# Queries and keys projected straight into the transposed layout, scores in 32-row tiles

**Profile.** One profiled execution on the slowest core, in us unless ns is written; L12 is line 12 of the kernel. 1 busy time (PEld: TensorE's weight loads), 2 busy tenths in 40 slices (PEclk: granted clock), 3 DMA queues, 4 the chain that ended last, 5 costly groups with the idle time before them and its releaser, 6 DMA issues. The chain is left out here.

```text
span 1060.9 us, 27790 instructions; the slowest of 8 cores (1053.2 to 1060.9 us)
## 1 busy us (share of the span) xinstructions
PE 963.7 (91%) x9750; PEld 869.6 (82%) x9750; DVE 752.4 (71%) x2617; ACT 708.6 (67%) x2018; POOL 643.6 (61%) x623
## 2 busy tenths in 40 slices
PE   4789999998888999999999999899999999668997
PEld 3678888898876788989888988889899999567886
DVE  2597888876356887787688768767876765379664
ACT  2668888887236687778777868787687753265530
POOL 1455656554166987776798678577866731446442
PEclk9689999999879999999999999999999999889999
DMA  6004332211141222232243323431222132522100
GB/s 154 23 23 78 109 103 70 71 42 32 40 120 56 82 80 68 61 87 84 72 120 86 106 83 89 131 89 53 81 81 81 36 93 84 171 81 79 51 1 20
DMA packets 92429, 81.43 MB, mean 77 GB/s; under 512 B 10306, under 2 KB 85124, under 8 KB 91524
## 3 DMA queue, kind: packets, MB, share of 16 engines
q1 hardware_dynamic: 82404, 73.15, 24.0%
q10 hardware_dynamic: 9504, 5.44, 2.0%
q0 software_dynamic: 384, 1.05, 0.3%
HBM read 52.66 MB, written 14.42 MB: 63 GB/s over the span
## 5 line engine op out<-in xcount | busy, mean ns | idle before, releaser
L1395 POOL TENSOR_TENSOR b_sb_probs<-b_sb_probs,b_sb_r_sum 128x384 f32<-128x384 f32 x128 | 107.4, 865 | 100.1 <-DVE b_sb_r_sum L1675 99.9
L1502 ACT ACTIVATE b_sb_probs<-b_sb_probs,b_sb_neg_top 128x192 f32<-128x192 f32 x256 | 113.1, 443 | 6.0 <-DVE b_sb_neg_top L1644 5.6
L589 ACT ACTIVATE a_probs<-a_probs,a_neg_top 128x128 f32<-128x128 f32 x256 | 99.0, 395 | 5.5 <-DVE a_neg_top L735 5.4
L61 PE MATMUL psum<-b_sb_fT_lo,b_sb_w_hi 128*128 128x256 f32 x352 | 101.2, 288 | 0.0
L63 PE MATMUL psum<-b_sb_fT_hi,b_sb_w_hi 128*128 128x256 f32 x352 | 98.4, 280 | 0.0
L62 PE MATMUL psum<-b_sb_fT_hi,b_sb_w_lo 128*128 128x256 f32 x352 | 98.3, 279 | 0.0
L496 POOL TENSOR_TENSOR a_probs<-a_probs,a_r_sum 128x512 f32<-128x512 f32 x64 | 65.3, 1042 | 52.6 <-DVE a_r_sum L759 50.1
L61 PE MATMUL psum<-b_sb_w_lo,b_sb_hT_hi 128*128 128x512 f32 x192 | 84.2, 438 | 5.0 <-DVE b_sb_qk_sin L1626 4.1
L62 PE MATMUL psum<-b_sb_w_hi,b_sb_hT_lo 128*128 128x512 f32 x192 | 76.8, 400 | 0.5 <-issue 0.5
L63 PE MATMUL psum<-b_sb_w_hi,b_sb_hT_hi 128*128 128x512 f32 x192 | 77.1, 402 | 0.0
L1644 DVE CUSTOM_DVE_ANT_0 b_sb_probs<-psum,b_sb_mask 128x192 f32<-128x192 f32 x256 | 73.4, 351 | 4.5 <-PE psum L1865 4.5
(11 more groups left out here) (325 smaller groups left out, 3651.3 us busy)
## 6 DMA issues: line engine op xcount, KB each, us to landing
Y<-b_sb_y SPq DMA_DIRECT2D x64, 128.0 KB, 2.1
b_sb_kT<-b_sb_kT SPq DMA_DIRECT2D x31, 256.0 KB, 3.5
b_sb_rope_in<-b_rope SPq DMA_DIRECT2D x16, 256.0 KB, 3.4
b_sb_res<-Y SPq DMA_DIRECT2D x32, 128.0 KB, 2.8
b_sb_v_far<-b_sb_v_own SPq DMA_DIRECT2D x64, 64.0 KB, 2.1
b_sb_x_f<-Y SPq DMA_DIRECT2D x64, 64.0 KB, 2.1
b_sb_res_f<-Y SPq DMA_DIRECT2D x32, 128.0 KB, 3.1
b_sb_h_in<-Y ACTq DMA_DIRECT2D x60, 64.0 KB, 2.1
```

The lines of the kernel that those rows point to most:

```text
L61: pe.matmul(out, w_hi, x_lo, start=first, stop=False)
L589: ins = act.activation(probs[b][:, h, :], probs[b][:, h, :], ACT.Exp, bias=neg_top[b][:, h:h + 1], scale=-1.0, accum_out=row_sum[b][:, h:h ...
L1395: pool.tensor_tensor(p, p, r, ALU.mult)\
L1502: ins = act.activation(probs[b][:, n // 2, :, n % 2, :], probs[b][:, n // 2, :, n % 2, :], ACT.Exp, bias=neg_top[b][:, n:n + 1], scale=-1. ...
```

**Old kernel.**

| | us |
|---|---|
| time, median of 3 | 1069.7 (1064.37 to 1070.44) |
| the profiled execution's span, slowest core | 1060.9 |
| spans of the 8 cores | 1053.2 to 1060.9 |

**Reference program.**

```python
h = shift_token(x)                       # second half of the features from the token before
q, k, v = jnp.split(h @ wqkv, 3, axis=-1)        # then to heads
q = l2norm(q) * qs
k = l2norm(k) * ksc
q = q * cos * scale + rotate_half(q) * sin * scale
k = k * cos / scale + rotate_half(k) * sin / scale
o = local_attention(q, k, v)             # 128 queries see their window and the one before
x = x + o @ wo
h = shift_token(x)
h = (h - mu) / jnp.sqrt(var + 1e-05) * lg + lb
h = h @ w1 + b1
a, g = jnp.split(h, 2, axis=-1)
x = x + (a * jax.nn.gelu(g)) @ w2 + b2
```

**Change tried.**

- The weights' columns are reordered, so that TensorE takes the weights as the stationary side and the tokens of both tiles as the moving side, and writes queries and keys with features on partitions and 256 tokens in the free axis: four jobs a step (`m` 0 and 1, of q and k). Partitions are four heads of 32 features; `a` is the half of the head. TensorE's transposes and ScalarE's copies of `qT` and `kT` go.
- The norm is now a sum over partitions. GpSimd adds the squares of the two halves, VectorE transposes in 32x32 blocks and sums; the inverse norm is spread back with another transpose.
- The rotation is four `scalar_tensor_tensor` on VectorE, which also carry the scale of queries and keys; GpSimd's pass that scaled the rotation table goes.
- The scores are sums of two products over 32 rows, with four row groups and two column groups of the array.
- The shift biases of both layers are computed in the first phase by 22 `tensor_tensor_reduce` of 256 elements on VectorE, from a transposed copy of `w1`; both sets of matmuls go.
- The first phase loads its first rows of x before the constants; every engine's order in the first and the second phase is a new one, the filler matmuls (`FILL_A`, `FILL_B`) are as they were.

```diff
-                    ins = product3(pe, ring.out(t, (job, b), B_INNER), hT_hi[b][:, c, :], hT_lo[b][:, c, :],
-                                   w_hi[:, c, part], w_lo[:, c, part], c == 0, c == KC - 1)
+                for a in range(2):
+                    col = n * B_INNER + (2 * m + a) * P
+                    for c in range(KC):
+                        ins = product3(pe, ring.out(t, (job, m), 512)[:, a * 256:a * 256 + 256], w_hi[:, c, col:col + P],
+                                       w_lo[:, c, col:col + P], hT_hi[:, c, :], hT_lo[:, c, :], c == 0, c == KC - 1)
...
-            def turn_qk(t, b):
-                    for i in range(pairs):
-                        ins = pe.transpose(ring.out(t, (job, b), 512)[:, i * P:(i + 1) * P],
-                                           qk_cos[b][:, n, 2 * i:2 * i + 2, :].rearrange("p h d -> p (h d)"), ident[:])
...
+                for r in range(2):
+                    for a in range(2):
+                        for half, to in ((0, HIGH), (1, LOW)):
+                            first = b * P + B_HALF * half
+                            for i in range(4):
+                                at = slice(B_QUAD * i, B_QUAD * i + B_QUAD)
+                                ins = pe.matmul(ring.out(t, (f"s{i}", b), 512)[to, r * B_SPAN:(r + 1) * B_SPAN],
+                                                qT[at, r, a, first:first + B_HALF], kT[at, r, a, first:first + B_SPAN],
+                                                start=(a == 0), stop=(a == 1))
...
+            def halves(t, m, n):          # GpSimd
+                pool.wait_ge(sq_ready[n][m], t + 1)
+                pool.tensor_tensor(qk_cos[n][m][:, 0, :], qk_sin[n][m][:, 0, :], qk_sin[n][m][:, 1, :], ALU.add)
...
+            def finish(t, m, n):          # GpSimd
+                pool.wait_ge(spread_ready[n][m], t + 1)
+                if t > 0:
+                    ring.wait_full(pool, t - 1, ("s3", 1))
+                    if n == 1:
+                        pool.wait_ge(k_moved, 16 * t)
+                to = kT[:, m, :, P:] if n else qT[:, m, :, :]
+                pool.tensor_tensor(to, qk_cos[n][m][:], qk_sin[n][m][:, 0:1, :].broadcast_to([P, 2, 2 * P]), ALU.mult)
...
+            def spin(t, m, n, job):       # VectorE
+                dve.wait_ge(half_ready[n][m], t + 1)
+                turned = own.mark(dve.transpose(blocks[:], qk_cos[n][m][:, 0, :]))
...
+                scaled(qk_cos[n][m][:, 1, :], 1, scale[1], cos)
+                own.after(turned)
+                summed = own.mark(dve.tensor_reduce(squares[n][m][:], blocks[:].rearrange("p (j d) -> p j d", d=B_QUAD), AX.X, ALU.add))
+                scaled(qk_cos[n][m][:, 0, :], 0, scale[0], cos)
+                own.after(summed)
+                dve.tensor_scalar(squares[n][m][:], squares[n][m][:], 1e-24, None, ALU.max)
+                scaled(qk_sin[n][m][:, 0, :], 1, minus, sin)
+                ring.read(t, scaled(qk_sin[n][m][:, 1, :], 0, scale[0], sin), (job, m))
+
+            def spread(t, m, n):          # VectorE
+                dve.transpose(qk_sin[n][m][:, 0, :].rearrange("p (j d) -> p j d", d=B_QUAD),
+                              r_norm[n][m][:, :, None].broadcast_to([P, B_HEADS, B_QUAD]))
...
+                for n in part:            # first phase, VectorE
+                    dve.tensor_tensor_reduce(out=w1_turned[:, n, :], in0=w1_turned[:, n, :], in1=shift_b[:, layer, :], scale=1.0, scalar=0.0,
+                                             op0=ALU.mult, op1=ALU.add, accum_out=raw["b1"][:, layer, n:n + 1])
...
-            def bias(t, _):               # TensorE, second phase; the like of it at the end of the first goes too
-                    for n in range(n_in):
-                        for c in range(KC):
-                            ins = pe.matmul(ring.out(t, ("bias", 0), n_in)[:, n:n + 1], w1_early[:, c, n * P:(n + 1) * P],
-                                            gb_next[:, 1, c:c + 1], start=(c == 0), stop=(c == KC - 1))
```

More of the change, by code:

```diff
@@ L98, in __init__ @@
         self.place = {use: (n % len(banks), n // len(banks)) for n, use in enumerate(uses)}
+        self.turn = {use: n for n, use in enumerate(uses)}
     def out(self, t, job, cols):
@@ L121, in wait_last_full, with wait_all_full, is_first @@
             self.wait_full(eng, t - 1, job)
+    def wait_all_full(self, eng, uses):
+        self.wait_full(eng, *max(uses, key=lambda use: self.turn[use]))
+    def is_first(self, t, job, other):
+        return self.turn[t, job] < self.turn[t, other]
     def wait_last_drained(self, eng, t, job):
@@ L216 @@
[L216 to L231, removed]
+    "pe": [("turn_f", 0, 1), ("turn_p", 0, 2), ("down", 1, 0), ("turn_p2", 0, 2), ("setup_a", 0, 65), ("project", 0,
+          3), ("values", 0, 2), ("up", 0, 1), ("turn_h", 1, 3), ("turn_p", 1, 2), ("up", 1, 1), ("turn_qk", 0, 3),
+          ("up", 2, 1), ("turn_p2", 1, 2), ("up", 3, 1), ("scores", 0, 3), ("values", 1, 2), ("project", 1, 3),
+          ("out", 0, 2), ("out", 1, 2), ("down", 0, 1), ("setup_f", 0, 3), ("turn_qk", 1, 3), ("scores", 1, 3),
+          ("turn_h", 0, 4)],
@@ L401, in load_r @@
                 raw_half(t, 0)
-                for n, of in (("gb", "b2_gb"), ("b1", "b2_b1")):
-                    if t == 5:
-                        sp.dma_start(raw[n][:], io[of][0]).then_inc(raw_in, 16)
+                if t == 5:
+                    sp.dma_start(raw["gb"][:], io["b2_gb"][0]).then_inc(raw_in, 16)
+                if t == 1:
+                    sp.dma_start(shift_b[:], io["b2_shift"].partition_broadcast(P)).then_inc(shift_in, 16)
+                    sp.dma_start(b1_next[:], io["b2_b1"]).then_inc(shift_in, 16)
+                if t in SHIFT_LOADS:
+                    layer = SHIFT_LOADS.index(t)
+                    if layer > 0:
+                        sp.wait_ge(shift_done, layer * B_IN)
+                    sp.dma_start(w1_turned[:], io["b2_w1T"][layer]).then_inc(turned_in, 16)
                 if t > 0:
@@ L627, in gelu @@
                 if m == 0:
-                    ring.wait_last_full(act, t, ("y", 1))
+                    if t > 0:
+                        ring.wait_all_full(act, [(t - 1, ("y", b)) for b in both])
                     if t == 0:
@@ L837, in moments_y, with shift @@
                 dve.tensor_scalar(var_y[:], mv_y[:, :, 1], EPS, None, ALU.add).then_inc(var_y_ready, 1)
+            def shift(t, _):
+                if t not in SHIFT_PARTS:
+                    return
+                layer, part = SHIFT_PARTS[t]
+                dve.wait_ge(shift_in, 32)
+                dve.wait_ge(turned_in, 16 * layer + 16)
+                for n in part:
+                    dve.tensor_tensor_reduce(out=w1_turned[:, n, :], in0=w1_turned[:, n, :], in1=shift_b[:, layer, :], scale=1.0, scalar=0.0,
+                                             op0=ALU.mult, op1=ALU.add, accum_out=raw["b1"][:, layer, n:n + 1]).then_inc(shift_done, 1)
+                if t == max(SHIFT_PARTS):
+                    dve.wait_ge(shift_done, B_LAYERS * B_IN)
+                    dve.tensor_tensor(raw["b1"][:], raw["b1"][:], b1_next[:], ALU.add).then_inc(shift_added, 1)
+                    dve.wait_ge(shift_added, 1)
             def finish(t, _):
@@ L1175, in layer_b @@
                 "values": ["o0", "o1"], "out": ["wo"]}
-        jobs.update(turn_f=["f"], up=["w"], down=["y"], bias=["bias"])
+        jobs.update(turn_f=["f"], up=["w"], down=["y"])
         ring = Ring(sem, psum, f"{name}_ring", range(8), [(t, (job, b)) for stage, t, b in turns(order["pe"], steps)
-                                                          if stage in jobs and (stage != "bias" or t == 0)
-                                                          for job in jobs[stage]])
-        consts_ready, rope_loaded, rope_ready = (sem(f"{name}_{n}") for n in ("consts_ready", "rope_loaded", "rope_ready"))
+                                                          if stage in jobs for job in jobs[stage]])
@@ L1186, in layer_b @@
-        k_moved, v_moved, k_ready = (each(n) for n in ("k_moved", "v_moved", "k_ready"))
+        sq_ready, half_ready, squares_ready, r_ready, spread_ready, rotated, qk_ready = (
+            [each(f"{n}_{of}") for of in "qk"] for n in (
+                "sq_ready", "half_ready", "squares_ready", "r_ready", "spread_ready", "rotated", "qk_ready"))
+        k_moved, v_moved = sem(f"{name}_k_moved"), each("v_moved")
+        projected = [(job, m) for job in "qk" for m in both]
         p_ready, stored = (each(n) for n in ("p_ready", "stored"))
@@ L1279, in load_r, with kmove @@
                 sp.dma_start(res_f[:, b, :], tile_rows(io["Y1"], t, b)).then_inc(r_loaded[b], 16)
-            def kmove(t, b):
-                to_t, to = after_tile(t, b)
-                if to_t == steps:
+            def kmove(t, _):
+                if t + 1 == steps:
                     return
-                ring.wait_drained(sp, t, ("kT", b))
-                for job in ("s2", "s3"):
```

(101 more changed lines are left out.)

406 lines of the change are left out of this document (179 added, 227 removed).

**Outcome.** Change in run time: +4.0%.

The changed kernel took 1121.8 us at the median of 4 runs, before it 1070.1 us in the same session; the ratio is 1.0395, with a 95% interval of 1.0318 to 1.0471. It is slower by about 4%. In two of its four executions the cores of one die ran at a lower granted clock and took longer; the ratio leaves these out. The execution with the profile took 1107.6 us on its slowest core, 46.7 us more than the 1060.9 us of before.

The account below looks back on a forecast made before the run. TensorE was taken to set the second phase's pace. Savings of 0.8 us a step for 16 steps (13 us), some 7 for the bias and 2 for earlier first loads made 22 us: 1048 us, range 1020 to 1084.

Parts of the forecast that it names:

- 31 us in a step that TensorE could do in 33: Second phase: VectorE's work grows by 4 us on 27 a step, to 31, still under TensorE's 33.
- each step become 0.8 us shorter: Second phase: of 1.7 us saved a step, 0.8 remains after waits; over 16 steps 13 us.
- VectorE's own added work: Second phase, queries and keys: 3.5 in place of 2.5 us a job, four times a step, 4 us more.
- TensorE's saving: Second phase: transposes of queries and keys go, about 2.2 us a step, counted as 1.7 for overlap.
- The strongest way to the other side: Second-phase scores: 32-row tiles run four at a time, 3 us a step dearer, about 1090 us; slower by over 1%: 0.21.
- The 7 us counted for the bias matmuls: Second layer's shift-bias matmuls, 8.3 us and 3.2 us of idle time, go once; some 7 us won.
- counted as 2 us won: First phase: the earlier first loads save 2 us.

**Why the forecast of 1048 us was wrong.**

**The main cause.** The change took work off TensorE, which set the pace, and put 3.8 us a step more on VectorE; VectorE instructions that it did not touch, or kept in another form, were besides held by GpSimd's for 3.9 us a step more. So VectorE became the engine that sets the pace. This is best seen in three steps of the second layer that run alike (35.2 us each before, 36.6 after, on all eight cores): VectorE's busy time went from 26.4 to 33.4 us a step, for 2.9 us more it stood for ScalarE's exponentials, and TensorE's waits, 2.1 us a step, all ended with a VectorE instruction. With the two full GpSimd passes over queries and keys cut to a quarter of their columns, and every VectorE instruction kept, the kernel took 0.996 of the time before (0.994 to 0.998) in place of 1.04: these steps fell to 33.9 us, and the start of the second phase came back too (76.6 us to the first normalisation in place of 93.1; 79.1 before). With the norm's VectorE instructions made short in place of that, the steps came back (34.8 us) but the start did not (93.7 us), and the time was 1.0185.

**"31 us in a step that TensorE could do in 33": the step that failed.** The forecast gave VectorE 31 us of work a step and GpSimd 27, and from there let each step become 0.8 us shorter. It added up each engine's own durations and left out what the two do to each other; VectorE was busy 33.4 us of an alike step, and the step became 1.4 us longer (1.8 in the mean of all). GpSimd's own sum was nearly right (28.4 us). The trace of the kernel after shows the waiting; the timeline of VectorE and GpSimd, start and duration in us:

```profile
499.92 1.29 POOL L1394 TENSOR_TENSOR b_sb_q_cos<-b_sb_q_cos,b_sb_q_sin 128x512 f32<-128x512 f32 x1
...
499.95 2.72 DVE L1751 TENSOR_SCALAR b_sb_xn<-b_sb_x_f,b_sb_mv,b_sb_rstd 128x256 f32<-128x256 f32 x2
...
501.17 1.35 POOL L1404 TENSOR_TENSOR b_sb_kT<-b_sb_k_cos,b_sb_k_sin 128x512 f32<-128x512 f32 x1
```

The two `xn` instructions start at 499.95 us. GpSimd's two instructions run from 499.92 to 501.21 and from 501.17 to 502.52, and the pair of `xn`, 0.40 us each where nothing is beside them, ends at 502.67, after 2.72 us: each waited out one GpSimd instruction. The Trainium skill, "SBUF — State Buffer", section "Who interferes with whom", says that VectorE and GpSimd share a pair of ports and that whoever comes second stands for the whole instruction, where VectorE's one is a `tensor_scalar` in a two-port mode or has two inputs in SBUF. This timeline agrees, with 2.72 us for the two instructions. The same section of the Trainium skill says that on this chip a `tensor_reduce` never contends. The trace agrees: the sum took 0.404 us, and 0.405 with GpSimd's passes short. Not every GpSimd instruction holds: beside the one that raises 128x8 elements to a power, 1.65 us long, `xn` took 0.37 to 0.41 us (28 times with the norm's instructions short), so here the measurement is narrower than the rule. In the three alike steps the stretched instructions are `xn` (0.40 to 1.40 us in the mean), the low part of the middle product `mid_lo` (0.56 to 0.78) and the clamp of the squares (0.31 to 0.35 for keys and 0.71 for queries). By their counts, two, five and four a step, these are 2.0 + 1.1 + 0.9, in all 3.9 us a step of waiting on VectorE more than before.

**VectorE's own added work: right.** The forecast was 3.5 in place of 2.5 us a job. Without the stretched clamp the instructions measured 0.43 + 0.40 + 2 x 0.46 + 2 x 0.47 + 0.43 = 3.1 in place of 2.2 us, 3.8 us a step. With the 3.9 us of waiting that makes 7.7 us; VectorE's busy time grew by 7.0 (26.4 to 33.4), as neighbouring records overlap by some 0.08 us and there are 12 more of them a step. In its fixed order VectorE also stood 2.9 us a step for the exponentials: with 33.4 us busy that leaves 0.3 of 36.6.

**TensorE's saving: about right, but only in the alike steps.** It was put at 1.7 us a step. In the alike steps TensorE was busy 35.0 of 35.2 us before and 33.3 of 33.9 us with GpSimd's passes short, where it set the pace again, although a tile's scores became dearer (43.0 us over 24 tiles, 1.79 us a tile, in place of 1.55). With the norm short these steps took 34.8 us. So with free neighbours the saving reaches the step, 1.3 us of it in the first of these versions. Over the whole phase the mean step gained only 0.1 to 0.2 us (34.05 and 33.95 in place of 34.15 us), as the six steps around the change of layer took 222.8 us with GpSimd's passes short and 219.2 before. In the kernel after they took 233.8; what they wait for there is not known.

**The strongest way to the other side: right side, wrong reason.** The prediction's rival, a time of about 1090 us, had the 32-row score pieces cost 1.5 us more a tile. They cost 0.24. With half of all score products left out the kernel still took 1.0345 of the time before.

**The start of the second phase: not foreseen.** The forecast gave no time to the filling of the second phase, from its first load to its first normalisation. It took 14 us more. Score tiles now wait for all four jobs of queries and keys, of both tiles, and the last pass of each is GpSimd's; TensorE stood 15.6 us at once for the one that writes `qT`. The 7 us counted for the bias matmuls went under here.

**The first phase: counted as 2 us won, lost 7 to 8.** The earlier loads do start the work 4 us sooner (the first statistics at 16.8 in place of 21.1 us), but the second phase's first load came at 299.2 in place of 291.1 us (medians of the eight cores: 296.2 and 289.5). With the new first phase in front of the old second phase the kernel took 1.010 of the time before (1.007 to 1.013), and with VectorE's 22 sums for the shift biases left out of the full change it took 1.0398, no less than with them. What is left is mainly the first phase's new order, under which VectorE's normalisations take longer (0.99 in place of 0.41 us for the one that writes `y_out`); that was argued from the traces and not tried by itself.

**What stays open.** Added work and waiting were not told apart in full. Moving `xn` to ScalarE, with nothing left out, took 2.5 us a step off VectorE, but only 0.9 us off the mean step (35.03 us), and the kernel took 1.0303 of the time before (1.0279 to 1.0326); the rest turned up as idle time before other VectorE instructions. The shortening of GpSimd's passes takes away both VectorE's waits and GpSimd's lateness, so the parts of these two in the 1.95 us that it took off the mean step (35.91 to 33.95) are not known. The steps around the change of layer, over half of the loss between the first and the last normalisation, were not taken apart, and the old orders of the first phase were not tried by themselves.

**What to carry to other kernels.**

When work moves off the engine that sets the pace, add up the engines that get it with what they wait for, not only with their durations: an instruction on VectorE with two inputs in SBUF, or a `tensor_scalar` there, was seen here to take its own time plus up to a whole GpSimd `tensor_tensor` on large operands when one is running, so look for a spread between the shortest and the mean duration of one group. The same order list can hide or show this: `xn` took 0.39 or 1.28 us by which GpSimd instruction ran beside it. And look at the fill, the alike steps and the change of layer each by itself: a new dependence on a slow engine costs in the fill even where the steps have room, and a mean step of 34.15 and 33.95 us hid steps of 35.2 and 33.9.

**What the runs showed of the hardware.**

- A VectorE instruction was held for a whole GpSimd instruction: a pair of normalisations took 2.72 us in place of 0.80. The longest hold came beside the split of the next layer's weights on GpSimd, which ends at 740.69 us in the kernel after; a low part of the middle product, 0.42 us where nothing was beside it, took 2.88 (timeline, start and duration):

```profile
737.23 3.46 POOL L1464 TENSOR_TENSOR b_sb_w_lo<-b_w_next,b_sb_w_hi 128x1536 fp32r<-128x1536 f32 x1
...
738.09 2.88 DVE L1774 TENSOR_TENSOR b_sb_mid_lo<-b_sb_mid,b_sb_mid_hi 128x256 fp32r<-128x256 f32 x1
```

- GpSimd's instruction that raises 128x8 elements to a power, 1.65 us long, did not hold them: normalisations of 128x256 that started beside it took 0.37 to 0.41 us, 28 times with the norm's instructions short, and 23 times 0.40 us in the kernel before, where 17 low parts beside it took 0.40 to 0.42.
- Block transposes of fp32 did not show it: 0.43 us for 128x256 in every version that kept them, and 0.20 us for 128x32, so that an eighth of the columns still cost half.
- Scores in 32x64 pieces (64 records a tile) took 1.79 us where 64x64 pieces (32 records) took 1.55 us: twice the pieces for 15% more time.
